# VectorE takes the turned maxima, the group mean and the group variance ahead of the projection tile's low half

## The chip, the cores and the metric

One NeuronCore of a Trainium2 chip runs the whole program. The metric is the device time of one execution in microseconds (us); the time before is the median of three runs. Engine names are those of the profile: PE is TensorE (PEld its weight loads), DVE is VectorE, ACT is ScalarE, POOL is GpSimd, SP is SyncE, which issues the transfers.

## What is computed

An attention block over 16 images of 512 channels by 1024 positions: a group norm over 32 groups, a projection to queries, keys and values, attention with 8 heads of 64 channels, an output projection, and the residual of the normalised input.

```python
xn = group_norm(xf, gamma, beta)                          # mean and variance over 16 channels x 1024
qkv = jnp.einsum('oc,bct->bot', w_qkv, xn) + b_qkv[None, :, None]
w = jnp.einsum('bct,bcs->bts', q, k)                      # q and k scaled by 64 ** -0.25 each
w = jax.nn.softmax(w.astype(jnp.float32), axis=-1)
out = jnp.einsum('bts,bcs->bct', w, v)
h = jnp.einsum('oc,bct->bot', w_proj, h) + b_proj[None, :, None]
return (xn + h)
```

## The kernel before

All five engines have a program of their own and meet by semaphores alone; the order of the work on each is written out by hand. The 16 images (b) are taken one after the other, each in four **phases** (p = 0 to 3), one for a pair of heads; g = 4b + p numbers the phases. Image 0 and image 15 stand outside a loop whose body holds two images. A phase is eight **rounds** (r = 0 to 7), and a round is the same on PE each time:

- `score` for step 2r: four matmuls of 512 columns into `sc` (lines 892 and 893);
- `max_pass`: four matmuls of 512 columns into `side` (line 871), rough scores of a later phase, from which a maximum for each query is taken. In rounds 0 to 6 it is the pass r + 1 of the next phase (g + 1); in round 7 it is pass 0 of the phase after that (g + 2);
- `weigh` for step 2r - 2: 24 short matmuls into `o_acc` (lines 908, 910 and, after the low part of the numerators is there, 916);
- the first half of a **projection tile**, `tile` part 0: six matmuls of 512 columns into the single bank `proj` (lines 800 to 802), then `score` and `weigh` for the odd step, and the second half of the tile, part 1.

The tile of a round is a piece of queries or keys ("qk", rounds 0 to 3), a piece of the output projection of the image before ("out", rounds 4 to 7 of phases 0 and 1) or a piece of the values of the next image ("v", rounds 4 to 7 of phases 2 and 3). VectorE empties `proj` one round later: `tile_low(r - 1)` is `qk_lower` (line 628), `v_lower` (634) or `add_output` (640). The first two wait until ScalarE has written the high half out of the same bank (`nat_h`, line 499, or `vh`, line 504); `add_output` waits for PE alone. PE writes into `proj` again only when that low half is done (`bank_free`).

VectorE's round goes: `tile_low(r - 1)`, the low numerators of step 2r - 1 (line 671; steps 1, 5, 9 and 13 are GpSimd's, line 381), `max_reduce` of the round's pass (line 654), the low numerators of step 2r.

At the end of round 6 PE turns the maxima of phase g + 1 with a transpose into `side` (`max_turn`, line 877). In round 7 VectorE copies them, scaled, to `max_row` (`max_finish`, line 661; 16 partitions x 128), SP sends them to row 64 of `q_main`, and only after `max_finish` may PE write the next pass into `side`:

```python
def max_pass(g, p, n):
    if n == 0:
        pe.wait_ge(qk_hi, QK * (g + 1))
        if not isinstance(g, int) or g > 0:
            pe.wait_ge(max_scaled, g)
```

In phase 0 the group norm of the next image runs along. PE sums the group means into `side` behind the transpose (line 789); in round 7 VectorE copies them (`gmean`, line 612) and forms the channels' variance about them (lines 614, 616, 618); PE waits for that copy too before its pass (`pe.wait_ge(gmean_copied, b + 2)`). PE sums the variances at the end of round 7 (line 793), and in round 0 of phase 1 VectorE takes them (`gn_var`, `var_eps`, line 622), for which both GpSimd (`affine_form`, line 387) and PE's pass of that round wait.

The order on VectorE around these steps, in its `phase`:

```python
elif p > 0:
    tile_low(b, p - 1, KT - 1, vpar, first, last)
...
if r == KT - 1 and has_next:
    max_finish(g + 1, start=False)
if norm and r == KT - 1:
    gn_center(b + 1)
if p == 1 and r == 0 and not last:
    gn_var(b + 1)
```

Of the kernel before, what the change touches and what calls it, by code (L numbers as in the profile page):

```python
# [25 lines left out]
KT = T // P  # L26
# [10 lines left out]
def attention_block_kernel(nc, x, gamma, beta, w_qkv_t, b_qkv, w_proj_t, b_proj, out):  # L37
# [11 lines left out]
    with ctx:  # L49
# [540 lines left out]
        def _(dve):  # L590
# [9 lines left out]
            def gn_stats(nb, n):  # L600
                c, a = n // 2, n % 2
                if a == 0:
                    dve.wait_ge(x_loaded[c], 16 * (nb + 1))
                nc.vector.bn_stats(stats[:, c, a, :], x_sb[:, c, a * HALF:(a + 1) * HALF]).then_inc(stats_done, 1)

            def gn_aggregate(nb):
                for c in range(CT):
                    nc.vector.bn_aggr(mv[:, c, :], stats[:, c, :, :].rearrange("p a s -> p (a s)")).then_inc(aggr_done, 1)

            def gn_center(nb):  # L610
                dve.wait_ge(gmean_summed, nb + 1)
                nc.vector.tensor_copy(gmean[:, :], side[:, 0, 0, 0:CT]).then_inc(gmean_copied, 1)
                dve.wait_ge(gmean_copied, nb + 1)
                nc.vector.tensor_tensor(dev[:, :], mv[:, :, 0], gmean[:, :], ALU.subtract).then_inc(dev_done, 1)
                dve.wait_ge(dev_done, nb + 1)
                nc.vector.tensor_tensor(dev2[:, :], dev[:, :], dev[:, :], ALU.mult).then_inc(dev2_done, 1)
                dve.wait_ge(dev2_done, nb + 1)
                nc.vector.tensor_tensor(chan_var[:, :], dev2[:, :], mv[:, :, 1], ALU.add).then_inc(chan_var_done, 1)

            def gn_var(nb):  # L620
                dve.wait_ge(gvar_summed, nb + 1)
                nc.vector.tensor_scalar(var_eps[:, :], side[:, 0, 0, 0:CT], EPS, None, ALU.add).then_inc(var_eps_done, 1)
# [9 lines left out]
            def v_lower(b, vpar, st, bank=proj):  # L632
                dve.wait_ge(v_hi, VB * b + st + 1)
                nc.vector.tensor_tensor(vl[:, vpar, st, :, :], by_head(bank[:, :]), vh[:, vpar, st, :, 0:D],  # L634
                                        ALU.subtract).then_inc(v_low, 1)
# [7 lines left out]
            def tile_low(b, p, r, vpar, first, last):  # L643
                kind = tile_kind(p, r, first, last)
                if kind == "qk":
                    qk_lower(b * PAIRS + p + 2, (p + 2) % PAIRS, r)
                if kind == "v":
                    v_lower(b + 1, 1 - vpar, key_tile(p, r))
                if kind == "out":
                    add_output(b - 1, p, r - 4)  # L650

            def max_reduce(g, n):
                dve.wait_ge(max_tile, g * KT + n + 1)
                nc.vector.tensor_reduce(max_all[:, :, n], side[:, :, :, :].rearrange("p h k t -> p h (k t)"), axis=AX.X,  # L654
                                        op=ALU.max).then_inc(max_reduced, 1)

            def max_finish(g, start=False):
                dve.wait_ge(max_turned, g + 1)
                if not start:
                    dve.wait_ge(max_stacked, 32 * g)  # L660
                nc.vector.tensor_scalar(max_row[:, :], side[0:2 * KT, 1, 1, 0:P], -1.0 / MS, None,  # L661
                                        ALU.mult).then_inc(max_scaled, 1)

            def low_numerators(g, s):
                if on_pool(g, s):
                    return
                n = g * STEPS + s
                dve.wait_ge(ph_done, n + 1)
                if s >= RING or not isinstance(g, int) or g > 0:
                    dve.wait_ge(pv_done, n - RING + 1)  # L670
                nc.vector.tensor_tensor(pl[:, s % RING, :, :], p32[:, s % 2, :, :], ph[:, s % RING, :, :],  # L671
                                        ALU.subtract).then_inc(pl_done, 1)

            def invert(g, u):
                dve.wait_ge(half_read, 4 * g + 2 * u + 2)
                if not isinstance(g, int) or g > 0:
                    dve.wait_ge(att_lo, 2 * g - 1 + u)
                nc.vector.reciprocal(inv_sum[:, u, :, :], att32[:, u, :, :, D]).then_inc(inv_done, 1)  # L678

            def phase(b, p, vpar, first, last):  # L680
                g = b * PAIRS + p
                start = first and p == 0
                has_next = not (last and p == PAIRS - 1)
                has_second = not (last and p >= 2)
                norm = p == 0 and not last
                for r in range(KT):
                    if r > 0:
                        tile_low(b, p, r - 1, vpar, first, last)
                    elif p > 0:
                        tile_low(b, p - 1, KT - 1, vpar, first, last)  # L690
                    else:
                        v_lower(b, vpar, KT - 1)
                    if r == KT - 1 and has_next:
                        max_finish(g + 1, start=False)
                    if norm and r == KT - 1:
                        gn_center(b + 1)
                    if p == 1 and r == 0 and not last:
                        gn_var(b + 1)
                    if r > 0:
                        low_numerators(g, 2 * r - 1)  # L700
                    elif not start:
                        low_numerators(g - 1, STEPS - 1)
                    if norm and r == KT - 2:
                        dve.wait_ge(stats_done, 2 * CT * (b + 2))
                    if r < KT - 1 and has_next:
                        max_reduce(g + 1, r + 1)
                    if r == KT - 1 and has_second:
                        max_reduce(g + 2, 0)
                    if norm and r == KT - 2:
                        gn_aggregate(b + 1)  # L710
                    if r == 1 and not start:
                        invert(g - 1, 1)
                    if r == KT // 2 + 1:
                        invert(g, 0)
                    low_numerators(g, 2 * r)
                    if norm and r in (1, 3, 5):
                        for n in range(3 * (r // 2), min(3 * (r // 2) + 3, 2 * CT)):
                            gn_stats(b + 1, n)
# [17 lines left out]
                gn_stats(0, n)  # L736
            dve.wait_ge(stats_done, 2 * CT)
            gn_aggregate(0)
            gn_center(0)
            gn_var(0)  # L740
            for c in range(CT):
# [18 lines left out]
            for p in range(PAIRS):  # L760
                phase(0, p, 0, True, False)
            with dve.Fori(0, (B - 2) // 2) as i:
                b = i * 2 + 1
                for p in range(PAIRS):
                    phase(b, p, 1, False, False)
                for p in range(PAIRS):
                    phase(b + 1, p, 0, False, False)
# [274 lines left out]
```

## Time and profile before

| | |
|---|---|
| time, median of 3 runs | 3440.42 us (3439.87 to 3443.06) |
| the profiled execution's own time | 3440.79 us |
| span of the profiled execution | 3438.9 us |
| TensorE clock granted, mean | 0.996 |
| PE busy | 3328.4 us, 97% of the span |
| VectorE busy | 2631.3 us, 77% |
| ScalarE busy | 2452.9 us, 71% |
| GpSimd busy | 1525.2 us, 44% |
| chain that ended last | PE 93% |

An engine's busy time is the union of its instructions. In the rows further down, a timeline row gives the start from the span's beginning, the duration, the engine, the line of the kernel before, what is written and read, and, in brackets, how long the engine sat idle before it and what ended that. A matmul's duration is modelled: matmuls follow each other sooner than one lasts, so the distance of two starts is the pace, not the duration. Where two instructions of one engine overlap by a few hundredths, the second entered as the first was leaving.

### The profile page before, as it was taken

Reading aid. Unit: us, or ns where it says so; the run is one execution under the profiler, and the core shown is the slowest. Engines: PE = TensorE matmul, PEld = TensorE weight load, DVE = VectorE, ACT = ScalarE, POOL = GpSimd, SP = SyncE. Lnnn points to the kernel's source line nnn. Section 1 sums busy time; section 2 is a strip of 40 time slices with the busy share of each in tenths; the row PEclk is TensorE's granted clock in tenths of the full one; section 3 lists DMA queues with packets and bytes.
Section 4 is the critical chain, followed back from the end, with each engine's and each line's share of the span. In section 5 each row is a group of like instructions: output and inputs, shape, how many; then the busy total and the mean of one; then the engine's idle time right before and its main releaser. Section 6 shows DMA issues by size and latency. Waiting matters only on the chain.

```text
span 3438.9 us, 93392 instructions
## 1 busy us (share of the span) xinstructions
PE 3328.4 (97%) x37040; PEld 1780.8 (52%) x37040; DVE 2631.3 (77%) x2277; ACT 2452.9 (71%) x2761; POOL 1525.2 (44%) x1019
## 2 busy tenths in 40 slices
PE   5999999999999999999999999999999999999998
PEld 2455555555555555555555455555555555555554
DVE  6878778777787777877777687876878778787775
ACT  2777777767777677776777777776777767777776
POOL 2443636345353453634436254353533626345442
PEclk9999999999999999999999999999999999999999
DMA  2222232232322423313223132222223231241231
GB/s 92 66 54 72 78 84 60 57 90 64 84 66 48 109 47 82 82 35 106 63 72 81 48 90 61 75 78 69 73 60 81 69 87 58 57 103 51 60 79 47
DMA packets 249869, 243.71 MB, mean 71 GB/s; under 512 B 159296, under 2 KB 159296, under 8 KB 249408
## 3 DMA queue, kind: packets, MB, share of 16 engines
q1 hardware_dynamic: 249408, 237.36, 27.3%
q8 instruction: 314, 5.14, 0.6%
q14 instruction: 147, 1.20, 0.1%
HBM read 69.22 MB, written 33.55 MB: 30 GB/s over the span
## 4 chain that ended last, share of the span: by engine, by line
PE 93%; issue 2%; ACT 2%; DVE 2%; POOL 0%; DMA 0%; SPq 0%; DVEq 0%; ACTq 0%; POOLq 0%
PE sc L892 12%; PE sc L893 12%; PE proj L800 12%; PE proj L802 12%; PE proj L801 12%; PE o_acc L908 8%; PE side L871 8%; PE o_acc L916 7%; PE o_acc L910 7%; ACT ph L527 1%; ACT p L520 1%; PE sc L800 1%; PE sc L801 1%; PE sc L802 1%; ACT vh L504 1%
## 5 line engine op out<-in xcount | busy, mean ns | idle before, releaser
L520 ACT ACTIVATE p<-sc 128x1024 f32<-128x1024 f32 x1024 | 1049.1, 1024 | 843.1 <-PE sc L893 832.2
L381 POOL TENSOR_TENSOR pl<-p,ph 128x1024 f16<-128x1024 f32 x252 | 539.1, 2139 | 1607.1 <-ACT ph L527 1603.9
L654 DVE TENSOR_REDUCE max_all<-side 128x2 f32<-128x2048 f32 x512 | 1169.5, 2284 | 67.1 <-PE side L871 66.9
L527 ACT ACTIVATE ph<-p 128x1024 f16<-128x1024 f32 x1024 | 1082.4, 1057 | 33.2
L671 DVE TENSOR_TENSOR pl<-p,ph 128x1024 f16<-128x1024 f32 x772 | 1025.8, 1329 | 22.8 <-ACT ph L527 22.8
L892 PE MATMUL sc<-q_cross,k_cross 128*128 128x512 f16 x2048 | 778.6, 380 | 30.6 <-issue 14.6
L893 PE MATMUL sc<-q_main,k_main 65*128 65x512 f16 x2048 | 780.7, 381 | 0.0
L908 PEld LDWEIGHTS o_acc<-vh,ph 128*128 128x128 f16 x8192 | 544.6, 98 | 278.1 <-issue 213.0
L908 PE MATMUL o_acc<-vh,ph 128*128 128x65 f16 x8192 | 635.9, 194 | 0.5 <-ACT ph L527 0.5
L910 PE MATMUL o_acc<-vl,ph 128*128 128x64 f16 x8192 | 630.8, 194 | 1.8 <-issue 1.8
L910 PEld LDWEIGHTS o_acc<-vl,ph 128*128 128x128 f16 x8192 | 533.1, 98 | 65.0 <-issue 2.6
L628 DVE SCALAR_TENSOR_TENSOR nat_l<-proj,bq,nat_h 128x512 f16<-128x512 f32 x248 | 186.2, 751 | 385.3 <-ACT nat_h L499 385.2
L916 PE MATMUL o_acc<-vh,pl 128*128 128x65 f16 x8192 | 416.7, 193 | 0.8 <-DVE pl L671 0.6
L802 PE MATMUL proj<-xh,wq_l 128*128 128x512 f16 x992 | 376.5, 380 | 0.0
L801 PE MATMUL proj<-xl,wq_h 128*128 128x512 f16 x992 | 376.3, 379 | 0.0
L800 PE MATMUL proj<-xh,wq_h 128*128 128x512 f16 x992 | 376.3, 379 | 0.0
L892 PEld LDWEIGHTS sc<-q_cross,k_cross 128*128 128x128 f16 x2048 | 204.3, 100 | 270.9 <-issue 22.7
L871 PE MATMUL side<-nat_h 64*128 64x512 f16 x2048 | 311.9, 383 | 31.0 <-DVE max_row L661 27.3
L893 PEld LDWEIGHTS sc<-q_main,k_main 65*128 65x128 f16 x2048 | 200.7, 98 | 230.6 <-issue 1.3
L916 PEld LDWEIGHTS o_acc<-vh,pl 128*128 128x128 f16 x8192 | 317.2, 98 | 1.2 <-DVE pl L671 1.2
L431 POOL TENSOR_TENSOR att_qh<-att,inv_sum 128x512 f16<-128x512 f32 x127 | 231.3, 1821 | 161.5 <-DVE inv_sum L678 161.5
L634 DVE TENSOR_TENSOR vl<-proj,vh 128x512 f16<-128x512 f32 x121 | 83.7, 692 | 219.3 <-ACT vh L504 219.3
(107 smaller groups left out, 3387.2 us busy)
## 6 DMA issues: line engine op xcount, KB each, us to landing
x_sb<-x SPq DMA_DIRECT2D x64, 512.0 KB, 6.6
stage<-x SPq DMA_DIRECT2D x120, 256.0 KB, 4.3
y<-stage SPq DMA_DIRECT2D x120, 256.0 KB, 2.0
q_cross<-nat_h SPq DMA_DIRECT2D x128, 128.0 KB, 2.3
q_cross<-nat_l SPq DMA_DIRECT2D x128, 128.0 KB, 2.3
k_cross<-nat_l SPq DMA_DIRECT2D x128, 128.0 KB, 2.6
k_cross<-nat_h SPq DMA_DIRECT2D x128, 128.0 KB, 2.7
q_main<-nat_h SPq DMA_DIRECT2D x128, 128.0 KB, 2.7
```

The costliest lines, as they stand in the source:

```text
L520: nc.scalar.activation(p32[:, s % 2, :, :], sc[:, :, :], ACT.Exp, scale=1.0 / MS).then_inc(exp_done, 1)
L527: nc.scalar.activation(ph[:, s % RING, :, :], p32[:, s % 2, :, :], ACT.Copy).then_inc(ph_done, 1)
L654: nc.vector.tensor_reduce(max_all[:, :, n], side[:, :, :, :].rearrange("p h k t -> p h (k t)"), axis=AX.X, op=ALU.max).then_inc(max_reduce ...
L671: nc.vector.tensor_tensor(pl[:, s % RING, :, :], p32[:, s % 2, :, :], ph[:, s % RING, :, :], ALU.subtract).then_inc(pl_done, 1)
L800: mm(bank, wh, mh, start=c == 0, stop=False)
L801: mm(bank, wh, ml, start=False, stop=False)
L802: last = mm(bank, wl, mh, start=False, stop=c == CT - 1)
L892: mm(sc[:, k, :], k_cross[:, par, h, keys], q_cross[:, par, h, queries], start=True, stop=False)
L893: last = mm(sc[:, k, :], k_main[:, par, h, keys], q_main[:, par, h, queries], start=False, stop=True)
L908: mm(o_acc[:, n * OW:(n + 1) * OW], ph[:, s % RING, k, queries], vh[:, vpar, st + k, head, 0:OW], start=st + k == 0 and n == 0, stop=False ...
L910: mm(o_acc[:, n * OW:n * OW + D], ph[:, s % RING, k, queries], vl[:, vpar, st + k, head, :], start=False, stop=False, skip_group_check=True)
L916: last = mm(o_acc[:, n * OW:(n + 1) * OW], pl[:, s % RING, k, queries], vh[:, vpar, st + k, head, 0:OW], start=False, stop=st + k == KT - ...
```

## The change

`gn_center` is cut in two: `gn_mean` waits for PE's sum and copies the group means, `gn_center` does the rest. On VectorE, `max_finish` and `gn_mean` of round 7, and `gn_var` of round 0 in phase 1, now stand ahead of `tile_low`; `gn_center` stays behind it. No instruction is added or taken away, no other engine's program changes, and no transfer moves in SP's queue. Lines of the changed kernel behind these are two to five higher.

```diff
-            def gn_center(nb):
+            def gn_mean(nb):
                 dve.wait_ge(gmean_summed, nb + 1)
                 nc.vector.tensor_copy(gmean[:, :], side[:, 0, 0, 0:CT]).then_inc(gmean_copied, 1)
+
+            def gn_center(nb):
                 dve.wait_ge(gmean_copied, nb + 1)
...
                 for r in range(KT):
+                    if r == KT - 1 and has_next:
+                        max_finish(g + 1, start=False)
+                    if norm and r == KT - 1:
+                        gn_mean(b + 1)
+                    if p == 1 and r == 0 and not last:
+                        gn_var(b + 1)
                     if r > 0:
                         tile_low(b, p, r - 1, vpar, first, last)
                     elif p > 0:
                         tile_low(b, p - 1, KT - 1, vpar, first, last)
                     else:
                         v_lower(b, vpar, KT - 1)
-                    if r == KT - 1 and has_next:
-                        max_finish(g + 1, start=False)
                     if norm and r == KT - 1:
                         gn_center(b + 1)
-                    if p == 1 and r == 0 and not last:
-                        gn_var(b + 1)
...
             gn_aggregate(0)
+            gn_mean(0)
             gn_center(0)
```

Two places of VectorE's order show it. First round 7 of phase 2, where the tile is a piece of the values (`vl`); before:

```order
L671 TENSOR_TENSOR pl<-p,ph 128x1024 [waits pv_done,ph_done]
L633 REGISTER_ALU
L634 TENSOR_TENSOR vl<-proj,vh 128x512 [waits v_hi]
L660 REGISTER_ALU [waits max_turned]
L661 TENSOR_SCALAR max_row<-side 16x128 [waits max_stacked]
L653 ISA
L654 TENSOR_REDUCE max_all<-side 128x2 [waits max_tile]
```

and now:

```order
L673 TENSOR_TENSOR pl<-p,ph 128x1024 [waits pv_done,ph_done]
L662 REGISTER_ALU [waits max_turned]
L663 TENSOR_SCALAR max_row<-side 16x128 [waits max_stacked]
L635 REGISTER_ALU
L636 TENSOR_TENSOR vl<-proj,vh 128x512 [waits v_hi]
L655 ISA
L656 TENSOR_REDUCE max_all<-side 128x2 [waits max_tile]
```

`max_row` and `vl` have changed places; the copy no longer stands behind the wait for ScalarE's high half (`v_hi`). Second, rounds 7 of phase 0 and 0 of phase 1, with the group norm and two pieces of the output projection (`stage`); before:

```order
L640 SCALAR_TENSOR_TENSOR stage<-proj,stage 128x512 [waits resid_done,out_summed]
L660 REGISTER_ALU [waits max_turned]
L661 TENSOR_SCALAR max_row<-side 16x128 [waits max_stacked]
L612 COPY gmean<-side 128x4 [waits gmean_summed]
L614 TENSOR_TENSOR dev<-mv,gmean 128x4 [waits gmean_copied]
L616 TENSOR_TENSOR dev<-dev 128x4 [waits dev_done]
L618 TENSOR_TENSOR chan_var<-dev,mv 128x4 [waits dev2_done]
...
L640 SCALAR_TENSOR_TENSOR stage<-proj,stage 128x512 [waits resid_done,out_summed]
L622 TENSOR_SCALAR var_eps<-side 128x4 [waits gvar_summed]
```

and now:

```order
L662 REGISTER_ALU [waits max_turned]
L663 TENSOR_SCALAR max_row<-side 16x128 [waits max_stacked]
L612 COPY gmean<-side 128x4 [waits gmean_summed]
L640 REGISTER_ALU
L642 SCALAR_TENSOR_TENSOR stage<-proj,stage 128x512 [waits resid_done,out_summed]
L616 TENSOR_TENSOR dev<-mv,gmean 128x4 [waits gmean_copied]
L618 TENSOR_TENSOR dev<-dev 128x4 [waits dev_done]
L620 TENSOR_TENSOR chan_var<-dev,mv 128x4 [waits dev2_done]
...
L624 TENSOR_SCALAR var_eps<-side 128x4 [waits gvar_summed]
L640 REGISTER_ALU
L642 SCALAR_TENSOR_TENSOR stage<-proj,stage 128x512 [waits resid_done,out_summed]
```

The copies of `max_row` and `gmean` and the variance's `var_eps` now come ahead of `stage`, and the three small steps on `dev` stay behind it.

## Rows read from the trace of the kernel before

**Rows 1.** The page: busy time and share of the span of each engine, with instructions.

```profile
PE 3328.4 (97%) x37040; PEld 1780.8 (52%) x37040; DVE 2631.3 (77%) x2277; ACT 2452.9 (71%) x2761; POOL 1525.2 (44%) x1019
```

**Rows 2.** Waits, PE only: what ended them, us in total, times, longest.

```profile
PE side L871 <- DVE max_row L661: 27.3, 31, 0.9
...
PE sc L892 <- ACT p L520: 13.1, 29, 1.2
```

**Rows 3.** Timeline, image 7, phase 2, from round 6 into round 7.

```profile
1701.75 1.21 DVE L671 TENSOR_TENSOR pl<-p,ph 128x1024 f16<-128x1024 f32 x1
...
1703.07 0.27 PE L877 MATMUL side<-ident,max_all 128*16 128x128 f32 x1
...
1703.46 0.60 ACT L504 ACTIVATE vh<-proj 128x512 f16<-128x512 f32 x1
...
1703.83 0.38 PE L893 MATMUL sc<-q_main,k_main 65*128 65x512 f16 x1
1704.09 0.69 DVE L634 TENSOR_TENSOR vl<-proj,vh 128x512 f16<-128x512 f32 x1 [1.13 <-ACT vh L504]
...
1704.70 0.27 DVE L661 TENSOR_SCALAR max_row<-side 16x128 f16<-16x128 f32 x1
...
1705.11 0.61 PE L871 MATMUL side<-nat_h 64*128 64x512 f16 x4 [0.90 <-DVE max_row L661]
...
1706.39 0.38 PE L800 MATMUL proj<-wq_h,xh 128*128 128x512 f16 x1
```

**Rows 4.** Timeline of PE, image 7, phase 1, round 1: a pass that waits for nothing.

```profile
1613.36 0.38 PE L892 MATMUL sc<-q_cross,k_cross 128*128 128x512 f16 x1
1613.58 0.38 PE L893 MATMUL sc<-q_main,k_main 65*128 65x512 f16 x1
1613.89 0.60 PE L871 MATMUL side<-nat_h 64*128 64x512 f16 x4
```

**Rows 5.** Timeline, image 7, phase 1, round 7.

```profile
1651.61 0.69 DVE L640 SCALAR_TENSOR_TENSOR stage<-proj,stage 128x512 f32<-128x512 f32 x1 [0.73 <-PE proj L802]
...
1652.17 0.38 PE L893 MATMUL sc<-q_main,k_main 65*128 65x512 f16 x1
1652.21 0.27 DVE L661 TENSOR_SCALAR max_row<-side 16x128 f16<-16x128 f32 x1
...
1652.63 0.61 PE L871 MATMUL side<-nat_h 64*128 64x512 f16 x4
```

**Rows 6.** Timeline, image 7, phase 0, round 7.

```profile
1599.72 0.69 DVE L640 SCALAR_TENSOR_TENSOR stage<-proj,stage 128x512 f32<-128x512 f32 x1
...
1600.10 2.13 POOL L381 TENSOR_TENSOR pl<-p,ph 128x1024 f16<-128x1024 f32 x1 [5.11 <-ACT ph L527]
...
1600.42 0.38 PE L893 MATMUL sc<-q_main,k_main 65*128 65x512 f16 x1
1600.52 0.14 DVE L612 COPY gmean<-side 128x4 f32<-128x4 f32 x1
...
1600.69 1.55 DVE L614 TENSOR_TENSOR dev<-mv,gmean 128x4 f32<-128x4 f32 x1
...
1600.91 0.61 PE L871 MATMUL side<-nat_h 64*128 64x512 f16 x4
...
1602.18 0.38 PE L800 MATMUL proj<-ah,wp_h 128*128 128x512 f16 x1
```

**Rows 7.** Timeline, image 7, phase 1, round 0.

```profile
1607.16 0.38 PE L893 MATMUL sc<-q_main,k_main 65*128 65x512 f16 x1
...
1607.47 0.61 PE L871 MATMUL side<-nat_h 64*128 64x512 f16 x4
```

**Rows 8.** Durations in ns, min/median/max, of line 671, DVE.

```profile
L671 DVE TENSOR_TENSOR pl<-p,ph x772: 1162/1215/3148, 95.2 to 3413.2; 128x1024 f16<-128x1024 f32 x193
```

**Rows 9.** Timeline, image 7, phase 0, round 6: `add_output` beside a GpSimd operation.

```profile
1592.75 1.04 POOL L433 TENSOR_TENSOR att<-att,inv_sum 128x512 f32<-128x512 f32 x1
1593.29 0.69 DVE L640 SCALAR_TENSOR_TENSOR stage<-proj,stage 128x512 f32<-128x512 f32 x1 [0.33 <-PE proj L802]
```

## The prediction

> **What bounds the kernel.** I read the shares of busy time first: PE works through 97% of the span, VectorE 77%, ScalarE 71%, GpSimd 44% [rows 1]. PE is the bound nearly everywhere, so only what shortens PE's own stretches or its waits shortens the program. The list of waits says which are left: the largest group of PE's waits is the pass into `side` held by `max_row`, 31 times, 27.3 us, 0.9 us at most [rows 2]. That list counts only from the modelled end of a matmul, so a hold shorter than the overlap of two matmuls isn't in it. I therefore read the timeline of one round 7 of each kind and measured from start to start.
>
> An undisturbed step from the last matmul of `score` to the first of a pass takes 1613.89 - 1613.58 = 0.31 us [rows 4]. Everything above 0.31 at the same place is a hold.
>
> **The hold in phases 2 and 3.** There the step takes 1705.11 - 1703.83 = 1.28 us [rows 3], so 0.97 us are lost. The reader is to see why: the transpose has ended at 1703.07 + 0.27 = 1703.34, VectorE has been idle since 1701.75 + 1.21 = 1702.96, and still `max_row` starts only at 1704.70, since it stands behind `vl`, which waits until ScalarE's `vh` ends at 1704.06. The pass starts 0.14 us after `max_row` has ended (1705.11 - 1704.97).
>
> After the change VectorE waits for the transpose alone. The nearest row for the time from a release to VectorE's start is that between `vh`'s end and `vl`'s start, 0.03 us [rows 3]; `max_row` then runs from about 1703.38 to 1703.65, and the pass could start from 1703.79. PE itself arrives at 1703.83 + 0.31 = 1704.14, so it finds the release 0.35 us old and waits for nothing. Gain 0.97 us. `vl` isn't delayed, since its own release comes at 1704.06.
>
> Such rounds stand in phases 2 and 3 of images 0 to 14, thirty of them (image 15 has no tile and no pass there). Term: 30 x 0.97 = 29.1 us.
>
> **The hold in phases 0 and 1.** The tile here is `stage`, which waits for PE only, so `max_row` is late by the 0.69 us of `stage` alone. In phase 1 the step is 1652.63 - 1652.17 = 0.46 us [rows 5], 0.15 too much. PE's order between transpose and score is that of rows 3, where the transpose ends 0.49 us before the last matmul of the score starts; that puts it at 1651.68, `max_row` at 1651.72 to 1651.99, and the pass is free from 1652.13, before PE's undisturbed 1652.48. Gain 0.15 us, in images 1 to 15: 2.3 us. In phase 0 the step is 1600.91 - 1600.42 = 0.49 us [rows 6], 0.18 too much, and PE waits for `gmean` there. With the same distance the transpose ends at 1599.93 at the latest, `max_row` takes 0.27 and `gmean` about 0.15 more, so `gmean` is done by 1600.4 instead of 1600.66; from there to the pass it was 0.25 us, giving 1600.65 against PE's undisturbed 1600.73. Gain 0.18 us, 15 times: 2.7 us. None of this is in image 0, which has no tile before round 7 of its first two phases. Term: 5.0 us.
>
> **The group variance.** In round 0 of phase 1 the step to the pass is 1607.47 - 1607.16 = 0.31 us [rows 7], just the undisturbed one. Taking `var_eps` ahead of `stage` gives PE nothing: 0 us. GpSimd gets it some tenths earlier, and it isn't the bound.
>
> **What the moved steps cost.** `stage` now starts behind `max_row`. In phase 1 it goes from 1651.61 to about 1651.95 and ends near 1652.64 instead of 1652.30. PE needs the bank empty for the next tile only after the pass and 24 short matmuls; in phase 0, where `gmean` lies ahead too, `stage` would end near 1601.1, and PE's tile starts at 1602.18 - 0.18 = 1602.00 [rows 6]: 0.9 us of cover. In phases 2 and 3 `vl` ends at 1704.78 as before, while PE's tile moves up from 1706.39 to 1705.42 [rows 3]: 0.64 us of cover. If these covers went, each round would lose the excess. `max_reduce` follows PE's earlier pass. The maxima go out to `q_main` earlier, never later; SP's queue has the same order. The three steps on `dev` come at most 0.4 us later and are needed 5 us on, at the end of the round. Cost: 0 us.
>
> **Does the gain stay?** PE arrives 0.97 us sooner at everything behind it. ScalarE, VectorE and GpSimd are at 71%, 77% and 44% and mostly wait on PE's output, so they follow it. I find no step in the next round whose release is independent of PE and later than its new arrival; the nearest is the `vl` cover above.
>
> **Sum.** 29.1 + 2.3 + 2.7 = 34.1 us. Against the profiled execution's own 3440.79 us (span 3438.9) that is 3406.7; the median shown, 3440.42, is 0.4 us lower, so 3406.3 by it. I forecast **3406.5 us**. Bounds of the unknown: the undisturbed step itself. If a pass released early could follow at the spacing of ordinary matmuls of 512 columns, 1613.58 - 1613.36 = 0.22 us [rows 4], 60 rounds would give 0.09 more each, 5.4 us: 3401. In the other direction, a release that I put 0.1 us too early costs nothing in phases 1 to 3, where 0.35 us are to spare, and in phase 0 a few hundredths.
>
> **A rule weighed.** In phase 0 `dev`, a tiny operation, lasts 1.55 us and ends with GpSimd's `pl` at 1602.23 [rows 6]: VectorE is held while GpSimd works. The `stage` of that round, pushed back to about 1600.4, now starts after GpSimd's `pl` (1600.10), where it used to start before. The row nearest to it is `stage` starting inside a GpSimd operation in round 6 and still lasting 0.69 us [rows 9], so I count no hold. The Trainium skill (SBUF — State Buffer, "Who interferes with whom") states that a VectorE instruction with two SBUF inputs is blocked for the whole of a GpSimd instruction that reads SBUF, and one with at most one SBUF input is not. By that rule `dev` is held and `stage`, whose other input is in PSUM, goes free: the trace agrees with both, 1.55 and 0.69 us.
>
> **Rivals.**
>
> *The transpose's result reaches VectorE late* (only with the score's matmuls behind it, whose last ends at 1704.21). No row shows this release by itself, since VectorE never waited for it at these places. Then `max_row` runs 1704.25 to 1704.52, the pass starts at 1704.66, 0.45 us earlier than before, and phases 0 and 1 gain nothing: 30 x 0.45 = 13.5 us, 3427. Against it: PE's other results reach VectorE within hundredths. Chance 0.08.
>
> *GpSimd holds the moved `stage` in phase 0.* It would end at 1602.23 + 0.69 = 1602.92, 0.9 us after PE wants the bank. 15 x 0.9 = 14 us are given back: 3420. Against it, rows 9. Chance 0.04.
>
> *The gain is taken back within the phase* by another release (ScalarE's `exp`, a transfer), or the order doesn't matter since PE's real limit lies elsewhere: 3440. For it speaks only that the idle time is a small share; against it, that the next group of PE's waits that repeats, 29 waits for `exp` [rows 2], stands, but for one of 0.3 us, in the first image and the last, by the same list cut into stretches. Chance 0.05.
>
> *Slower: VectorE comes late to the transpose.* The low numerators ahead of round 7 last 1.21 us, but that line reaches 3.15 us [rows 8], when GpSimd works beside it. Were they stretched so in every round 7, VectorE would be free at 1704.90, the pass would start at 1704.90 + 0.27 + 0.14 = 1705.31, 0.2 later than before; in phases 0 and 1, where VectorE is fully loaded up to `stage`, the stretch of 1.94 us less the moved 0.69 and the hold's slack would cost some 1 us each. 30 x 0.2 + 30 x 1.0 = 36 us: 3476. It decides from a stretch of about 0.7 us on in phases 2 and 3 (first the 0.35 spare, then the gain is eaten). Against it: GpSimd is idle for 5 us up to the `pl` of step 13 [rows 6], and everything moves with PE. Chance 0.02.
>
> *The change does nothing to the order on PE*: the orders shown exclude it.
>
> **Numbers.** The forecast has 0.81, and its own range is 3401 to 3412, the upper end for a third of the 0.97 us lost in half of the thirty rounds. The other cases are at 3420, 3427, 3440 and 3476. From 3401 to 3421 the first two cases, 0.85, are inside; runs of one kernel lie up to 3 us apart, which that holds too. A measurement of this kernel can tell about 0.2% from no change, 6.9 us. Faster by more: 0.81 + 0.08 + 0.04 = 0.93. Within it: 0.05. Slower: 0.02.
>
> **What would show it.** In the new profile PE's waits on `max_row` should fall from 31 to one or two, and the step from `score` to pass in round 7 should be 0.31 us in all four phases; `max_row` should start within 0.1 us of the transpose's end, before `vl`; `vl` should still follow `vh` at once. PE's busy time should stay near 3328 us and its share rise to 98%. A new wait of PE on `vl` or `stage` (line 800), or a `stage` longer than 0.70 us in phase 0, would show the covers gone. The prediction is wrong if the pass still starts over 0.5 us after the score, or if it doesn't and the phases are as long as before.

## The result and the profile after

The changed kernel takes 3406.63 us (median of 5 runs, 3404.59 to 3413.02); the kernel before, on the same chip, 3440.42 us (5 runs, 3439.36 to 3444.16). The ratio is 0.9904, 95% interval 0.9890 to 0.9917. The profiled execution took 3404.59 us, its span is 3402.7 us. Run again later beside twelve runs of the kernel before (3437.62 us), the change took 3407.25 us, a ratio of 0.9915 (0.9901 to 0.9928).

The page's first line, the answer to [rows 1], and PE's longest groups of waits, the answer to [rows 2]:

```profile
PE 3321.6 (98%) x37040; PEld 1778.4 (52%) x37040; DVE 2640.2 (78%) x2277; ACT 2451.6 (72%) x2761; POOL 1519.9 (45%) x1019
```

```profile
PE o_acc L805 <- DVE wp_l L750: 23.5, 1, 23.5
PE sc L897 <- issue: 14.2, 6, 2.6
PE sc L897 <- ACT p L520: 12.9, 28, 1.2
PE side L794 <- DVE mv L608: 12.3, 1, 12.3
```

The group "`side` held by `max_row`", 31 waits and 27.3 us before, has left the top of the list; one wait of 0.3 us is left, in image 0. PE's busy time is 7 us lower. Some 4 us of that are the view's: the last matmul of the score counts 0.38 us where the pass is held, and only 0.31 us where the pass follows at once, in sixty rounds.

Phase 2 of image 7, round 6 into 7, the place of [rows 3]; in the changed kernel line 882 is the transpose, 898 the score, 663 `max_row`, 636 `vl`, 876 the pass and 805 the next tile:

```profile
1683.92 1.21 DVE L673 TENSOR_TENSOR pl<-p,ph 128x1024 f16<-128x1024 f32 x1
...
1685.24 0.27 PE L882 MATMUL side<-ident,max_all 128*16 128x128 f32 x1
...
1685.63 0.60 ACT L504 ACTIVATE vh<-proj 128x512 f16<-128x512 f32 x1
1685.64 0.28 DVE L663 TENSOR_SCALAR max_row<-side 16x128 f16<-16x128 f32 x1 [0.52 <-PE side L882]
...
1686.00 0.38 PE L898 MATMUL sc<-q_main,k_main 65*128 65x512 f16 x1
1686.26 0.69 DVE L636 TENSOR_TENSOR vl<-proj,vh 128x512 f16<-128x512 f32 x1 [0.33 <-ACT vh L504]
1686.32 0.60 PE L876 MATMUL side<-nat_h 64*128 64x512 f16 x4
...
1687.59 0.38 PE L805 MATMUL proj<-wq_h,xh 128*128 128x512 f16 x1
```

`max_row` is done at 1685.92, before `vh` (1686.23). From score to pass it is 1686.32 - 1686.00 = 0.32 us instead of 1.28. `vl` follows `vh` by 0.03 us, as before, and ends 0.64 us before the tile that needs its bank.

Phase 0 of image 7, round 7, the place of [rows 6]; line 642 is `stage`, 616 `dev`:

```profile
1582.42 0.28 DVE L663 TENSOR_SCALAR max_row<-side 16x128 f16<-16x128 f32 x1 [0.23 <-PE side L882]
...
1582.59 2.13 POOL L381 TENSOR_TENSOR pl<-p,ph 128x1024 f16<-128x1024 f32 x1 [5.11 <-ACT ph L527]
1582.63 0.14 DVE L612 COPY gmean<-side 128x4 f32<-128x4 f32 x1
1582.70 0.67 DVE L642 SCALAR_TENSOR_TENSOR stage<-proj,stage 128x512 f32<-128x512 f32 x1
...
1582.92 0.38 PE L898 MATMUL sc<-q_main,k_main 65*128 65x512 f16 x1
1583.23 0.60 PE L876 MATMUL side<-nat_h 64*128 64x512 f16 x4
1583.29 1.45 DVE L616 TENSOR_TENSOR dev<-mv,gmean 128x4 f32<-128x4 f32 x1
```

`stage` starts 0.11 us after GpSimd's `pl` and still takes 0.67 us; the step to the pass is 0.31 us instead of 0.49. Over all images the step is 0.31 or 0.32 us in each of the sixty rounds. In round 0 of phase 1, which follows, VectorE and GpSimd (`rstd`, line 387) run beside each other like this:

```profile
1589.24 1.01 POOL L387 TENSOR_TENSOR rstd<-var_eps,minus_half 128x4 f32<-128x4 f32 x1 [4.25 <-DVE var_eps L624]
1589.78 1.22 DVE L673 TENSOR_TENSOR pl<-p,ph 128x1024 f16<-128x1024 f32 x1
```

The sum shows in the length of an image, from `max_row` of phase 0 to that of the next image. First the kernel before, then the changed one; the two rows of the kernel before are those of images 7 and 8, which both lie in one pass of the loop's body, and the one row of the changed kernel is that of image 8, whose image 7 is at 1582.42 above:

```profile
1600.32 0.27 DVE L661 TENSOR_SCALAR max_row<-side 16x128 f16<-16x128 f32 x1
...
1808.78 0.27 DVE L661 TENSOR_SCALAR max_row<-side 16x128 f16<-16x128 f32 x1
```

```profile
1788.60 0.28 DVE L663 TENSOR_SCALAR max_row<-side 16x128 f16<-16x128 f32 x1 [0.24 <-PE side L882]
```

Before it is 208.46 us, now 1788.60 - 1582.42 = 206.18 us: 2.28 us less, and all images within a body have these lengths to 0.02 us. Where the loop turns, six times, an image is 3 to 6 us longer, and not by the same each time. From image 1 to image 15 it was 3280.89 - 336.75 = 2944.14 us before and is 3244.52 - 334.12 = 2910.40 us now. Less 14 images of the plain length, the six turns cost 25.7 us before and 23.9 us now, 26.6 us in the profile of the repeated run.

### The profile page after: what moved, and what is told of

Read it like the earlier page. It is cut to its first block, busy times and chain, and to the rows that moved or that the text cites. A ratio compares the mean times of both kernels' runs of the same rounds, so it can differ in the third digit from the quotient of the medians.

```text
span 3402.7 us, 93392 instructions
## 1 busy us (share of the span) xinstructions
PE 3321.6 (98%) x37040; PEld 1778.4 (52%) x37040; DVE 2640.2 (78%) x2277; ACT 2451.6 (72%) x2761; POOL 1519.9 (45%) x1019
## 4 chain that ended last, share of the span: by engine, by line
PE 96%; DVE 1%; issue 1%; ACT 1%; POOL 0%; DMA 0%; SPq 0%; DVEq 0%; POOLq 0%; ACTq 0%
PE sc L897 13%; PE sc L898 13%; PE proj L805 12%; PE proj L806 12%; PE proj L807 12%; PE o_acc L913 9%; PE side L876 8%; PE o_acc L921 7%; PE o_acc L915 7%; ACT p L520 1%; PE sc L805 1%; PE sc L807 1%; PE sc L806 1%; DVE max_all L656 0%; DVE pl L673 0%
## 5 line engine op out<-in xcount | busy, mean ns | idle before, releaser
L897 PE MATMUL sc<-q_cross,k_cross 128*128 128x512 f16 x2048 | 777.9, 380 | 30.2 <-issue 14.2
```

The costliest lines, as they stand in the source:

```text
L897: mm(sc[:, k, :], k_cross[:, par, h, keys], q_cross[:, par, h, queries], start=True, stop=False)
```

## The experiments

My theory: in round 7, PE waits for `max_row` alone (and `gmean` in phase 0); the hold is 0.97 us in thirty rounds and 0.15 to 0.18 us in thirty others, and what is moved back is covered. Rivals: the gain is a sum of many small shifts; part is GpSimd's earlier start; PE has other slack, so the amounts mean little. The ratios are against the kernel before, run on the same chip each time. It took 3436.45 to 3438.60 us there, 2 to 4 us less than in the first comparison, so the times expected below, which start from 3440 and 3407 us, are best compared by the ratios and by the length of an image.

### One part of the change at a time

The maxima alone go ahead, the group mean and the variance stay behind the tile:

```diff
                     if r == KT - 1 and has_next:
                         max_finish(g + 1, start=False)
-                    if norm and r == KT - 1:
-                        gn_mean(b + 1)
-                    if p == 1 and r == 0 and not last:
-                        gn_var(b + 1)
...
                         v_lower(b, vpar, KT - 1)
                     if norm and r == KT - 1:
+                        gn_mean(b + 1)
+                    if norm and r == KT - 1:
                         gn_center(b + 1)
+                    if p == 1 and r == 0 and not last:
+                        gn_var(b + 1)
```

> Only the copy of the turned maxima goes ahead of the tile's low half; the group mean's copy and the variance stay behind it. By my account phases 2 and 3 give 29.1 us and phase 1 gives 2.3 us as in the full change, but in phase 0 PE's pass also waits for the group mean, and that copy now stands behind maxima and tile together: the pass starts about 0.3 us later than in the kernel before, 15 times, 4 us lost. So about 3413 us. Rival: the maxima alone set the pass, the group mean's place is worth nothing: 3409 us or less, with the step from score to pass at 0.31 us in phase 0.

Measured: 3413.78 us (3407.78 to 3415.90), ratio 0.9929 (0.9916 to 0.9943); an image is 206.56 us. Phases 1 to 3 have steps of 0.31, phase 0 has 0.69 to 0.70 (in image 15, which has no group norm beside it, 0.31):

```profile
1588.45 0.67 DVE L642 SCALAR_TENSOR_TENSOR stage<-proj,stage 128x512 f32<-128x512 f32 x1
...
1588.74 0.38 PE L898 MATMUL sc<-q_main,k_main 65*128 65x512 f16 x1
1589.05 0.14 DVE L612 COPY gmean<-side 128x4 f32<-128x4 f32 x1
...
1589.43 0.39 PE L876 MATMUL side<-nat_h 64*128 64x512 f16 x2 [0.32 <-DVE gmean L612]
```

The pass waits for `gmean`, which now stands behind `stage`: in phase 0 this is worse by 0.20 us than the kernel before (I had expected 0.3) and by 0.38 than the full change. That is why the mean has to move with the maxima.

The other half alone, with `max_finish` behind the tile and `gn_mean` and `gn_var` ahead of it:

```diff
-                    if r == KT - 1 and has_next:
-                        max_finish(g + 1, start=False)
                     if norm and r == KT - 1:
                         gn_mean(b + 1)
...
                         v_lower(b, vpar, KT - 1)
+                    if r == KT - 1 and has_next:
+                        max_finish(g + 1, start=False)
```

> Only the group mean and the group variance go ahead of the tile's low half; the maxima stay behind it. By my account nothing is gained: phases 1 to 3 keep their steps of 0.46 and 1.28 us, and in phase 0 the maxima come some tenths later than before, so 3440 to 3445 us. Rival: the group norm's steps carried part of the gain (an earlier start of GpSimd's chain on the variance): 3430 to 3436 us.

Measured: 3441.26 us (11 runs), ratio 1.0014 (1.0005 to 1.0023); an image is 208.68 us against 208.46. The steps are 0.71 to 0.72, 0.46, 1.28 and 1.29 us in phases 0 to 3. Phase 0 is worse by 0.23 us, which accounts for the whole 0.22 us of the image: nothing else moves, and GpSimd's earlier start is worth nothing.

The maxima ahead in phases 2 and 3 alone:

```diff
-                    if r == KT - 1 and has_next:
+                    if r == KT - 1 and has_next and p >= 2:
                         max_finish(g + 1, start=False)
...
                         v_lower(b, vpar, KT - 1)
+                    if r == KT - 1 and has_next and p < 2:
+                        max_finish(g + 1, start=False)
```

with the group norm's steps at their old places.

> Only the copy of the maxima, and only in phases 2 and 3, goes ahead. By my account 30 rounds give 0.97 us each, 29.1 us: about 3411 us, with steps of 1.28 us gone to 0.31 in phases 2 and 3 and 0.46 and 0.49 left in phases 1 and 0. Rival: the gain is the sum of many small shifts in all phases, and half the rounds give half of it: about 3423 us.

Measured: 3409.81 us, ratio 0.9925 (0.9911 to 0.9938); an image is 206.52 us, 1.94 = 2 x 0.97 less than before. The steps are 0.49, 0.46, 0.31 and 0.31. Half of the rounds hold 85% of the gain; the rival of many small shifts falls.

### How much room is ahead of the maxima

More copies of the turned maxima, to a tile that nobody reads, stand ahead of the real one in each round 7. With one more:

```diff
+                if not start:
+                    for _ in range(1):
+                        nc.vector.tensor_scalar(max_row2[:, :], side[0:2 * KT, 1, 1, 0:P], -1.0 / MS, None, ALU.mult)
                 nc.vector.tensor_scalar(max_row[:, :], side[0:2 * KT, 1, 1, 0:P], -1.0 / MS, None,
                                         ALU.mult).then_inc(max_scaled, 1)
```

> The changed kernel with one more copy of the turned maxima (to a spare tile) ahead of the real one in every round 7, about 0.2 us from start to start. The changed kernel's trace leaves 0.26 us between the earliest possible release of the pass and PE's arrival in phases 1 to 3, and some 0.2 us in phase 0. By my account the time stays, 3407 us, within 3 us. Rival: the pass follows the release directly and 0.31 us is itself a hold: 60 rounds times 0.2 us, 3419 us.

Measured: 3406.66 us, ratio 0.9913 (0.9896 to 0.9929), and the steps of the sixty rounds stay at 0.31 or 0.32: the room is there, and 0.31 us is PE's own step, not a hold. With three more, each to a place of its own:

```diff
+                for k in range(more):
+                    nc.vector.tensor_scalar(max_more[:, k, :], side[0:2 * KT, 1, 1, 0:P], -1.0 / MS, None, ALU.mult)
...
-                        max_finish(g + 1, start=False)
+                        max_finish(g + 1, start=False, more=3)
```

> The changed kernel with three more copies of the turned maxima, each to a place of its own, ahead of the real one in every round 7, about 0.6 us in all. By my account the spare time of 0.26 us (0.2 in phase 0) is used up and the rest is paid: 30 x 0.34 + 15 x 0.35 + 15 x 0.39 = 21 us over the changed kernel, with the step from score to pass near 0.65 to 0.7 us. Rival: PE has other slack behind the pass and takes the delay back: within 5 us of the changed kernel.

Measured: 3426.82 us (7 runs), ratio 0.9969 (0.9958 to 0.9980), 19.6 us over the changed kernel run beside it; an image is 207.62 us, 1.44 more, where 2 x 0.34 + 0.35 + 0.39 = 1.42 was expected. In the loop the steps are 0.66 to 0.67 us in phases 1 to 3 and 0.69 to 0.70 in phase 0. Phase 2 of image 7:

```profile
1697.73 0.68 DVE L665 TENSOR_SCALAR max_more<-side 16x128 f16<-16x128 f32 x3 [0.52 <-PE side L885]
...
1698.08 0.38 PE L901 MATMUL sc<-q_main,k_main 65*128 65x512 f16 x1
1698.33 0.27 DVE L666 TENSOR_SCALAR max_row<-side 16x128 f16<-16x128 f32 x1
...
1698.75 0.61 PE L879 MATMUL side<-nat_h 64*128 64x512 f16 x4 [0.28 <-DVE max_row L666]
```

Each copy adds 0.20 us; the first costs nothing and the rest is paid in full. PE takes none of it back.

### How much room is behind the maxima

A maximum over some columns of a weight tile, result unused, stands between `max_finish` and the tile's low half in phases 2 and 3:

```diff
                     if r == KT - 1 and has_next:
                         max_finish(g + 1, start=False)
+                        if p >= 2:
+                            nc.vector.tensor_reduce(spare[:, :], wq_l[:, 0, 0:640], axis=AX.X, op=ALU.max)
```

> The changed kernel with a VectorE operation of some 0.7 us (a maximum over 640 columns of a weight tile, result unused) between the maxima's copy and the tile's low half, in phases 2 and 3 alone. It delays the low half by about 0.4 us; PE wants the bank 0.6 us after the low half's old end. By my account nothing is paid: 3407 us, within 3. Rival: the low half's place is on the path as well: 30 x 0.4 us, 3419 us.

Measured: 3405.72 us, ratio 0.9912 (0.9896 to 0.9929), an image 206.18 us: nothing is paid. The operation takes 0.80 us, and `vl` starts 0.32 us later after `max_row` than without it; of the 0.64 us between its end and the next tile, 0.34 are left. With 1536 columns:

> The same with 1536 columns, some 1.7 us. The low half then ends 0.6 us after PE wants the bank: by my account about 0.7 us in each of 30 rounds, 21 us, 3428 us, with a new wait of PE on the low half. Rival: the bank isn't what PE waits for, or other work takes its place: 3407 us.

Measured: 3437.69 us (10 runs), ratio 1.0002 (0.9992 to 1.0011): the whole gain is gone. Phase 2 of image 7, and the waits of PE:

```profile
1702.90 1.73 DVE L693 TENSOR_REDUCE spare<-wq_l 128x1 f32<-128x1536 f16 x1
...
1704.56 0.67 DVE L637 TENSOR_TENSOR vl<-proj,vh 128x512 f16<-128x512 f32 x1
...
1705.28 0.39 PE L808 MATMUL proj<-wq_h,xh 128*128 128x512 f16 x1 [0.49 <-DVE vl L637]
```

```profile
PE sc L900 <- issue: 24.4, 6, 4.3
...
PE proj L808 <- DVE vl L637: 14.7, 31, 0.5
```

The bank is what PE waits for then, and an image is 207.51 us, 1.33 more: 0.66 in each of the two phases, near the 0.7 expected. Those are 20 us; the runs show 31 (3437.69 against 3406.66 with one more copy, measured beside it). The rest lies at the loop's turns: in this trace the six turns cost 39.0 us over the plain length instead of the 24 to 27 of the changed kernel, and PE's waits on "issue", once per turn, have grown from 14.2 to 24.4 us. I didn't expect that, and why a turn grows isn't settled here.

### The loop's turns

The runs of a kernel with the loop spread by 2 to 10 us, and the turns in their traces are unequal. To have the hold without them, both kernels were run with the seven pairs of images written out:

```diff
-            with dve.Fori(0, (B - 2) // 2) as i:
+            for i in range((B - 2) // 2):
```

and the same in the other four programs (SP's `sp.snap(i * 2 + k)` becomes `i * 2 + k`). First the changed kernel:

> The changed kernel with the loop over seven pairs of images written out, the same instructions in a straight line. In the changed kernel's trace a pair of images takes 206.2 us per image within the loop body and some 4 us more where the loop turns, six times. If those 4 us are the loop's turn, 3407 - 25 = 3382 us. Rival: loading of code costs the same wherever it comes, or more often in straight code: 3407 us or above.

Measured: 3378.30 us (3377.92 to 3379.07), ratio to the kernel before 0.9825 (0.9811 to 0.9838). Each of the images 1 to 14 takes 206.17 to 206.19 us, as within the loop's body, and the turns are gone. It beats both kernels. It is also 3.7 us faster than expected: the spans of the repeated changed kernel and of this one differ by 28.5 us (3404.7 and 3376.2), of which the turns are 26.6, and 1.3 more lie behind the start of round 7 of image 15's phase 0 and 0.5 ahead of that of image 0. What shortens those ends isn't shown. Then the kernel before:

> The kernel before with its loop written out. If the change's gain is the same hold in each round and the loop's turn is a cost of its own, this stands 34 us over the changed kernel written out (3378): 3412 us. Rival: part of the 34 us comes from how the loop's turn falls against the work (in the trace of the changed kernel the turns are 1.9 us shorter in sum): then the distance is 32 us or less, 3408 to 3410 us.

Measured: 3407.47 us (3406.85 to 3408.20), an image 208.13 us. The distance is 29.2 us, below the 34 of my account (the two were run on different chips, where the kernel before took 3437.62 and 3438.60 us; their spans differ by 29.4 us). The rival's "32 us or less" covers it, but not for its reason: the difference isn't in the turns, since an image itself now gains 208.13 - 206.18 = 1.95 us where it gained 2.28 in the loop. The steps in this trace are 0.32 us in phase 0 (0.49 with the loop), 0.46 in phase 1 and 1.20 to 1.21 in phases 2 and 3 (1.28 to 1.29). So the holds themselves are shorter in straight code: 30 x 0.89 + 15 x 0.15 = 29.0 us, near the distance measured. ScalarE and VectorE in phase 2 of image 7 show where; first the kernel before in the loop, the stretch ahead of [rows 3]:

```profile
1700.83 0.38 PE L893 MATMUL sc<-q_main,k_main 65*128 65x512 f16 x1
1701.32 1.02 ACT L520 ACTIVATE p<-sc 128x1024 f32<-128x1024 f32 x1 [1.42 <-PE sc L893]
...
1702.51 1.06 ACT L527 ACTIVATE ph<-p 128x1024 f16<-128x1024 f32 x1
```

and in straight code:

```profile
1685.23 0.38 PE L893 MATMUL sc<-q_main,k_main 65*128 65x512 f16 x1
1685.64 1.02 ACT L520 ACTIVATE p<-sc 128x1024 f32<-128x1024 f32 x1 [1.42 <-PE sc L893]
...
1686.83 1.06 ACT L527 ACTIVATE ph<-p 128x1024 f16<-128x1024 f32 x1
...
1687.46 0.27 PE L877 MATMUL side<-ident,max_all 128*16 128x128 f32 x1
...
1687.78 0.60 ACT L504 ACTIVATE vh<-proj 128x512 f16<-128x512 f32 x1
...
1688.41 0.69 DVE L634 TENSOR_TENSOR vl<-proj,vh 128x512 f16<-128x512 f32 x1 [1.06 <-ACT vh L504]
```

`vh` starts 0.05 us after the transpose's end, 0.12 in [rows 3]. It isn't `vh` itself that is released sooner: in both kernels it stands right behind `ph`, 0.95 us from start to start, and `ph` 1.19 us behind `p`. It is `p` (the exponential) that follows the last matmul of its score by 0.49 us in the loop and by 0.41 in straight code, and the rest of the chain moves with it.

The orders quoted ahead of the prediction suggest the cause. In the loop a wait may need a value that a register instruction computes first. Where two waits precede an operation, that register instruction can stand behind the first of them: `REGISTER_ALU [waits max_turned]`, then `max_row [waits max_stacked]`, so it runs only once the transpose has released it. With the change `max_row` starts 0.13 us behind the transpose in the loop (1685.64 against 1685.51) and 0.04 us behind it in straight code:

```profile
1673.81 0.27 PE L882 MATMUL side<-ident,max_all 128*16 128x128 f32 x1
...
1674.12 0.28 DVE L663 TENSOR_SCALAR max_row<-side 16x128 f16<-16x128 f32 x1 [0.43 <-PE side L882]
```

`vl` also waits for a value from a register, but its register instruction waits for nothing, and `vl` starts 0.03 us behind `vh` with the loop and without. In phase 0 PE's pass starts 0.25 us after `gmean` has ended in [rows 6] and 0.08 us after it in straight code, which is why the hold of that phase is gone there:

```profile
1585.09 0.14 DVE L612 COPY gmean<-side 128x4 f32<-128x4 f32 x1
...
1585.31 0.61 PE L871 MATMUL side<-nat_h 64*128 64x512 f16 x4
```

The kernels with the loop hold a check of this within one run: images 0 and 15 stand outside the loop. In the changed kernel's trace `max_row` starts 0.04 us behind the transpose in phases 2 and 3 of image 0 and in phases 0 and 1 of image 15, and 0.13 us behind it in all four phases of images 1 to 14. In the same trace `p` follows its score by 0.41 or 0.42 us in nearly all steps of images 0 and 15, and by 0.49 or 0.50 in four of five steps between them. Before the change, the step in phases 2 and 3 is 1.20 and 1.21 us in image 0 and 1.28 and 1.29 in images 1 to 14. Both traces have a register instruction of `max_finish` in 56 rounds, those of the fourteen images within the loop, and none outside it.

Last, the changed kernel again, on the chip of the kernel before written out:

> The changed kernel itself once more, beside the kernel before on the chip of these runs, to have its ratio with the same company: 0.990 to 0.991.

Measured: 3407.25 us, ratio 0.9915 (0.9901 to 0.9928), a little above what I expected and within the interval of the first result.

## Why the prediction was right

- **The bound and the hold.** Right. Forecast 3406.5 us, measured 3406.63. The waits on `max_row` went from 31 to 1, and the step from 1.28, 0.46 and 0.49 us to 0.31 in all phases.
- **29.1 us from phases 2 and 3.** Shown by the run in which these alone were changed: 1.94 us per image, 2 x 0.97. In image 0, outside the loop, the hold is 0.89 and 0.90 us, 0.15 us less in all.
- **5.0 us from phases 1 and 0.** An image gives 2.28 us in all, so 0.34 for these two against 0.33 worked out. The mean's copy has to move for it: without that phase 0 loses 0.20 us instead of gaining 0.18. I counted `gmean` in 15 images; image 15 has no group norm beside it, and its phase 0 step was 0.46 us, a gain of 0.15.
- **0 us from the group variance.** Right: in the run with group mean and variance alone, what an image loses is the step of phase 0, so the variance gives nothing. It was not run by itself.
- **What is pushed back costs nothing.** Right, and its room was measured: an operation of 0.80 us behind the maxima is free, one of 1.73 us costs 0.66 us per round, and more at the loop's turns, which isn't explained.
- **Does the gain stay?** Right; three more copies were paid to within 0.02 us per image.
- **The release of the transpose.** I put 0.03 us from its end to `max_row`, and named 0.1 us as the sign; it is 0.13. The step that failed is the choice of the nearest row: `vl` follows `vh` by 0.03 us with its register instruction already done, while that of `max_row` itself waits for the transpose. It cost nothing: of the 0.35 us that I thought to spare, 0.26 are there. The rival with the late release is out: `max_row` starts while the score's matmuls still run.
- **The undisturbed step** is 0.31 us, not the 0.22 of my lower bound; one more copy leaves it as it is.
- **GpSimd and the moved `stage`.** Not held: 0.67 us with `pl` already running. `dev`, with two inputs in SBUF, still ends with `pl`. The rule of the Trainium skill (SBUF — State Buffer, "Who interferes with whom") as cited in the prediction agrees with both. Another pair, `rstd` and `pl` in the result's rows, doesn't fit it: VectorE's `pl` has two inputs in SBUF, starts within a GpSimd instruction that reads SBUF, and takes 1.22 us as elsewhere. The span of a GpSimd instruction in the profile is rough, so this shows only that such a VectorE instruction isn't held for the whole of that span each time.
- **Where the median is.** 34.1 us were worked out; by image lengths the change gives 14 x 2.28 = 31.9 us in the loop and about 2 us in image 0. The profiled pair differs by 36.2 us, since its turns happened to be 1.8 us shorter in sum and start and end differ by some tenths. The medians of the two comparisons differ by 33.8 and 30.4 us, and the two variants that cost nothing stand 30.1 and 31.0 us below the kernel before. The only trace of the kernel before is of a run at 3440.79 us, slower than its later medians, so what its turns cost in those runs isn't known; in the trace with group mean and variance alone they cost 19.9 us in sum. The agreement within 0.1 us of the median is partly luck; what the moved steps give is settled by the image lengths, to which the turns add or from which they take some microseconds.

## What to carry to other kernels

In an in-order engine's program, ask of each wait what is queued behind it for somebody else: a copy of 0.27 us stood behind a wait for a third engine and held the engine that bounds the kernel for 0.97 us, thirty times. Measure such a hold from start to start against the same step where nothing waits; the list of waits missed the holds of 0.15 to 0.18 us altogether. When several values release the same instruction, move all of them: the one left behind made its phase slower than it had been without the change.

## What the runs showed that I had not expected

- In the loop some operations start later behind what releases them than outside it: `max_row` 0.13 us after the transpose's end against 0.04, `p` mostly 0.49 against 0.41 or 0.42 us after its last score matmul, the pass 0.25 against 0.08 us after `gmean`. In the orders shown, `max_row` has a register instruction that itself waits for the release; `vl`, whose register instruction waits for nothing, isn't delayed. Holds that such a start leads to grow with it (0.97 against 0.89 us). That the register instruction is the cause fits all these places, but no run moved it alone.
- The turn of a loop with a body of two images costs about 4 us, between 2.8 and 7.1 us in the traces here; six of them make 20 to 39 us, and with them goes most of the spread of the runs (1.2 and 1.4 us from lowest to highest in straight code, 8.4 us in the first five runs of the changed kernel). Straight code ran at the body's own pace, 206.18 us per image, in all fourteen images.
- A small operation on GpSimd changed its length with the order: `rstd` (line 387), 16 times, had a median of 1.92 us before, when it started behind VectorE's low numerators, and 1.01 us now that it starts ahead of them. It made no difference to the length of an image.
